# A sorting kernel's idle keys are carried between two buffers by SyncE's transfers instead of VectorE copies

### What does this kernel compute?

```python
def conv(x):                                   # x: (4, 64, 64, 256), normalised over channels
    x3 = x.reshape(4, 4096, 256)
    corr = einsum('bmf,bnf->bmn', x3, x3) / 256
    s = -sort(-corr, axis=-1)                  # 16384 rows of 4096 keys, descending
    return take(s, ranks, axis=-1)             # 256 ranks of each row
x = x + conv(_ln_c(x))
t = x.reshape(4, 4096, 256)
x = t + ffn(_ln_t(t))     # 1048576 edges of graph attention give each token's two experts of four;
                          # an expert is gelu(t @ W1 + b1) @ W2 + b2, of 512 hidden units
```

### Which lines change?

SyncE begins eight transfers per merge from one key buffer to the other (two sets of edges, two halves, two ends of a block), each once its half of the merge's first stage is written; VectorE waits for them where it waited for its own copies. SyncE's other transfers now stand at fixed places between these. ScalarE begins the stores of the table and of each expert's y, one half tick or two after its copy. In a later phase a semaphore per slot becomes one for all slots.

```diff
             if what in ("turn", "table"):
                 put(on_act, h + 2, r, what)
+                if what == "table":
+                    put(on_act, h + 4, r, "store table")
...
                 put(on_act, h + 1, r, ("out", what[1]))
+                put(on_act, h + 3, r, ("store", what[1]))
...
-            def store_y(i, e):
-                sp.wait_ge(y_copied, i * EXPERTS + (e + 1))
-                sp.dma_start(of(y_p[:, :, e], i), ys[:]).then_inc(y_out, 16)
+            def carry(i, p, which, h):
+
+                source, target = (keys[n % 2][:, h * M:(h + 1) * M] for n in (first_of(p), first_of(p) + 1))
+                sp.wait_ge(sorted_, (i * N_FULL + first_of(p)) * 2 + (h + 1))
+                for edge in range(2):
+                    sp.dma_start(edges_of(target, p, which)[:, :, edge, :], edges_of(source, p, which)[:, :, edge, :]
+                                 ).then_inc(carried[which][h], 16)
...
-            for _, what, of_what in sorted(due, key=lambda x: x[0]):
-                what(*of_what)
+            for i in range(PAIRS + 1):
+                for s, (p, k) in enumerate(STAGES[:N_FULL]):
+                    if i < PAIRS and p == k:
+                        for which, h in ((0, 0), (0, 1), (1, 0), (1, 1)):
+                            carry(i, p, which, h)
+                    if i > 0 and s == ADD_AT:
+                        store_x2(i - 1)
+                    if i > 0 and s == NORM_AT:
+                        load_x2(i - 1)
+                    if s == NORM_AT and (i + 2) % PAIRS_OF_IMAGE == 0 and (i + 2) // PAIRS_OF_IMAGE < IMAGES:
+                        load_image((i + 2) // PAIRS_OF_IMAGE)
...
-            def carry(source, target, to, p, which, i, s):
-
-                dve.wait_ge(sorted_, (i * N_FULL + (s + 1)) * 2)
-                nc.vector.tensor_copy(edges_of(target[:, 0:to], p, which),
-                                      edges_of(source[:, 0:to], p, which)).then_inc(carried, 1)
...
-                            if h == 0 and k in (p // 4, p // 16):
-                                dve.wait_ge(carried, i * N_CARRIED + carried_before(s))
+                            if k in (p // 4, p // 16):
+                                dve.wait_ge(carried[k == p // 16][h], (i * len(MERGES) + MERGES.index(p) + 1) * 32)
...
+            def store_y(i, e):
+                act.wait_ge(y_copied, i * EXPERTS + (e + 1))
+                act.dma_start(of(y_p[:, :, e], i), ys[:]).then_inc(y_out, 16)
```

More of the change, by code:

```diff
@@ L1441, in pool_rows @@
     fe_copied = [sem(f"fe_copied{s}") for s in range(SLOTS)]
-    sorted_, carried = sem("sorted"), sem("carried")
+    sorted_ = sem("sorted")
+    carried = [[sem(f"carried{which}{h}") for h in range(2)] for which in range(2)]
     tailed = sem("tailed")
@@ L1502, in load_x2 @@
                 sp.dma_start(x2[:], of(x_p, (i + 1) % PAIRS)).then_inc(resid_in, 16)
-            def store_table(i):
-                sp.wait_ge(tab_copied, i + 1)
-                sp.dma_start(of(tab_p, i), tab[:]).then_inc(tab_out, 16)
             sp.dma_start(b.xnt[:], b.hk_d[:, :, 0:M]).then_inc(hk_in, 16)
@@ L1700, in sparse @@
                     dve.wait_ge(sorted_, (i + 1) * 2 * N_FULL)
-                    dve.wait_ge(carried, (i + 1) * N_CARRIED)
                 else:
@@ L1770, in sort @@
                         last.then_inc(sorted_, 1)
[L1771 to L1774, removed]
                     if after_first and s == ADD_AT:
@@ L1844, in expert_out, with store_table @@
                 nc.scalar.activation(ys[:], psum[:, 6:8, 0:D], ACT.Copy).then_inc(y_copied, 1)
+            def store_table(i):
+                act.wait_ge(tab_copied, i + 1)
+                act.dma_start(of(tab_p, i), tab[:]).then_inc(tab_out, 16)
+            def store_y(i, e):
+                act.wait_ge(y_copied, i * EXPERTS + (e + 1))
+                act.dma_start(of(y_p[:, :, e], i), ys[:]).then_inc(y_out, 16)
             def ffn_piece(i, what):
@@ L1848, in ffn_piece @@
                     deviation(i)
+                elif what == "store table":
+                    store_table(i)
+                elif what[0] == "store":
+                    store_y(i, what[1])
                 elif what == "turn":
@@ L1881, in _ @@
                     expert_out(i, e)
+                    store_y(i, e)
         @block.gpsimd
@@ L1954, in segment_max @@
     got_in = of_slots("got_in")
-    spread_ready, turned = of_slots("spread_ready"), of_slots("turned")
+    spread_ready, turned = sem("max_spread_ready"), of_slots("turned")
     best_ready = [sem(f"max_best_ready{n}") for n in range(2)]
@@ L2018, in _ @@
                                             ALU.max).then_inc(best_ready[s % 2], 1)
-                    dve.wait_ge(spread_ready[s], i + 1)
+                    dve.wait_ge(spread_ready, (i + 1) * N + s)
                     dve.wait_ge(got_in[s], (i + 1) * (16 * EQ))
@@ L2031, in _ @@
             rounds = act.value_load(loops_i[0:1, 1:2], min_val=1, max_val=MOST)
+            act.sem_inc(spread_ready, N - 1)
             with act.Fori(0, rounds) as i:
@@ L2041, in _ @@
                                                         bias=got[s][:, q, h:h + 1], scale=MASKED)
-                    last.then_inc(spread_ready[s], 1)
+                    last.then_inc(spread_ready, 1)
         @block.tensor
@@ L2049, in _ @@
                 for s in R:
-                    pe.wait_ge(spread_ready[s], i + 1)
+                    pe.wait_ge(spread_ready, (i + 1) * N + s)
                     pe.wait_ge(best_ready[s % 2], i * (N // 2) + s // 2 if s >= 2 else i * (N // 2))
@@ L2065, in _ @@
                     pool.wait_ge(source_ready, i * N + (s + 1))
-                    pool.wait_ge(spread_ready[s], i)
+                    pool.wait_ge(spread_ready, i * N + s)
                     pool.wait_ge(store_out[s], i * 16)
```

### What does the profiler show before the change?

One profiled execution on the slowest core, in us unless ns is written; L12 is line 12 of the kernel. 1 busy time (PEld: TensorE's weight loads), 2 busy tenths in 40 slices (PEclk: granted clock), 3 DMA queues, 4 the chain that ended last, 5 costly groups with the idle time before them and its releaser, 6 DMA issues. The chain is left out here.

```text
span 25977.8 us, 619175 instructions
## 1 busy us (share of the span) xinstructions
PE 23098.4 (89%) x255215; PEld 10544.6 (41%) x255216; DVE 23898.1 (92%) x21685; ACT 20330.4 (78%) x26898; POOL 4007.8 (15%) x1536
## 2 busy tenths in 40 slices
PE   2688999999999999999999999999999999964583
PEld 1453344434434433443344334433433443423583
DVE  8883999999999999999999999999999999996535
ACT  1577888888888888888888888888888888856810
POOL 0002999990000000000000000000000000005600
PEclk6899999999999999999999999999999999986755
DMA  2000000000000000000000000000000000001104
GB/s 90 20 2 18 6 7 8 8 7 7 8 13 7 8 7 7 7 7 7 14 7 8 7 7 7 8 7 14 7 7 7 7 7 8 7 7 18 18 10 159
DMA packets 410197, 383.17 MB, mean 15 GB/s; under 512 B 185732, under 2 KB 367504, under 8 KB 405712
## 3 DMA queue, kind: packets, MB, share of 16 engines
q1 hardware_dynamic: 323362, 295.61, 3.6%
q0 software_dynamic: 49024, 10.52, 0.5%
q10 hardware_dynamic: 35120, 38.02, 0.4%
HBM read 188.29 MB, written 155.66 MB: 13 GB/s over the span
## 5 line engine op out<-in xcount | busy, mean ns | idle before, releaser
L1813 ACT ACTIVATE z<-psum 128x1024 f32<-128x1024 f32 x11286 | 11309.9, 1049 | 1170.7 <-PE psum L1557 1150.6
L1557 PE MATMUL psum<-z,net 32*32 32x512 f32 (+2 forms) x142272 | 10888.5, 600 | 174.4 <-issue 102.7
L1720 DVE TENSOR_TENSOR arena<-arena 128x1024 f32<-128x1024 f32 (+9 forms) x4906 | 10098.4, 2058 | 399.8 <-ACT arena L1809 395.8
L1721 DVE TENSOR_TENSOR arena<-arena 128x1024 f32<-128x1024 f32 (+9 forms) x4906 | 10094.9, 2058 | 0.0
L1557 PE MATMUL psum<-cst,net 32*32 32x512 f32 (+2 forms) x70720 | 6627.0, 601 | 65.5 <-issue 30.7
L1813 ACT ACTIVATE cst<-psum 128x1024 f32<-128x1024 f32 x5610 | 5917.5, 1055 | 44.7 <-PE psum L1557 40.3
L1557 PEld LDWEIGHTS psum<-z,net 32*32 32x32 f32 (+2 forms) x142272 | 2794.2, 112 | 6251.0 <-issue 6116.2
L2071 POOL DMA_INDIRECT arena<-table_d,arena x752 | 774.1, 1029 | 17939.3 <-DVE arena L1995 17732.1
L1901 POOL DMA_INDIRECT sorted_d<-word_s,place_s x768 | 3226.4, 4201 | 249.9 <-issue 232.2
L1557 PEld LDWEIGHTS psum<-cst,net 32*32 32x32 f32 (+2 forms) x70720 | 1694.0, 112 | 3360.7 <-issue 3161.8
L1551 PE MATMUL psum<-rows,arena 128*128 128x256 f32 x8192 | 1953.6, 393 | 152.4 <-ACT arena L1809 52.0
(11 more groups left out here) (252 smaller groups left out, 13171.9 us busy)
## 6 DMA issues: line engine op xcount, KB each, us to landing
y_d<-ys SPq DMA_DIRECT2D x256, 256.0 KB, 2.1
arena<-y_d SPq DMA_DIRECT2D x64, 1024.0 KB, 5.5
arena<-in_x SPq DMA_DIRECT2D x34, 512.0 KB, 5.1
x<-in_x SPq DMA_DIRECT2D x65, 256.0 KB
xnt_d<-arena SPq DMA_DIRECT2D x32, 512.0 KB, 3.1
hk_d<-arena SPq DMA_DIRECT2D x32, 512.0 KB, 4.3
arena<-hk_d SPq DMA_DIRECT2D x4, 4096.0 KB, 13.6
x_d<-x SPq DMA_DIRECT2D x64, 256.0 KB, 2.6
```

The lines of the kernel that those rows point to most:

```text
L1557: last = nc.tensor.matmul(bank[to:to + width, to_bank, :], b.net[rr, first:first + width], flat[rr, chunk * BANK:(chunk + 1) * BANK], star ...
L1720: nc.vector.tensor_tensor(hi_out, hi_in, lo_in, ALU.max)
L1721: return nc.vector.tensor_tensor(lo_out, hi_in, lo_in, ALU.min)
L1813: last = nc.scalar.activation(flat, bank, ACT.Abs)
```

### How fast was the old version?

| | |
|---|---|
| median of 3 runs | 25983.9 us (25977.49 to 25988.94) |
| profiled execution | 25979.5 us, span 25977.8 us |
| busy over the span | PE 89%, DVE 92%, ACT 78% |
| from 12000 to 16000 us of the span | PE busy 3893.60, DVE 3982.01, ACT 3466.71 us; PEclk 0.99 |
| DMA queue q1 over the span | 323362 packets, 295.61 MB, 3.6% of 16 engines |
| DVE in the merge of 512: second half of its first stage begins | 12078.82 us |
| DVE in that merge: first half of the stage at distance p // 4 begins | 12088.90 us |
| image load arena<-hk_d | 3 in 4000 to 22000 us, 14.2 us to landing |

### Did it help?

The kernel needs nearly the same time, 0.45% less.

The changed kernel takes 25872.35 us (25839.03 to 25878.56, 6 runs) against 25982.53 us for the kernel before on the same chip (6 runs). The ratio is 0.9955, with a 95% interval from 0.9942 to 0.9968: about 110 us less. The profiled execution is the quickest of the six, with a span of 25837.3 us, so its own difference of 140 us is somewhat larger than the median's.

The account below looks back on a forecast made before the run. Two nearly balanced chains bound the pooled phase, so VectorE could give back only what TensorE and ScalarE wait for it. 80 + 7 + 20 - 20, about 87 us less, gave 25897 us, between 25790 and 26000 us.

Parts of the forecast that it names:

- the gain is capped by the feeding engines: Pooled phase: TensorE and ScalarE feed VectorE, so of some 440 us freed only their waits for it come back.
- VectorE's waits for ScalarE before, read as 28 us: Pooled phase before the change: VectorE stands still for ScalarE 13 times, about 28 us in 18000 us.
- 80 us for the end of ScalarE's waits: Pooled phase: ScalarE's 68.1 us of waits for VectorE, scaled to some 21000 us, give a gain of 80 us.
- 20 us for the backlog: End of the pooled phase: VectorE's backlog when the last pair arrives gives perhaps 20 us.
- The last sort itself: The last pair's sort, which nothing overlaps, gives 7 us without VectorE's copies.
- 20 us charged for ScalarE's issues: Pooled phase: five more transfers a pair at 0.567 us, 181 us in all, mostly in idle time; 20 us charged.
- 24 us for the small packets of the merge of 256: Merge of 256: about 8000 packets at 46 ns over 16 engines take 24 us; VectorE should seldom wait.
- the strongest contrary case: Packets or issue take twice as long; VectorE waits 10 us per merge of 256, TensorE is delayed: 26250 us; slower: 0.13.
- Image loads hold up carries, and slack takes it up: Three times SyncE waits for an image load ahead of later carries; VectorE's new slack takes up most of it.
- 87 us net: Whole kernel: 80 + 7 + 20 - 20, about 87 us less; faster by over 0.2% with 0.64.

### Why was the prediction right, and which of its terms were not?

**The cause.** The kernel became 110 us faster (25982.53 to 25872.35 us) because TensorE and ScalarE hardly wait for VectorE any more, and because VectorE is less far behind when its last pair arrives. With VectorE's copies put back and all the rest of the change kept, the kernel took 0.9998 of the time before, and ScalarE's waits for VectorE were 64.6 us from 4000 to 22000 us; with the change they are 7.9 us. The copies had taken some 444 us of VectorE's time (about 1.73 us for the two of a merge, 256 times), and the kernel could use a quarter of it.

**That the gain is capped by the feeding engines: right.** The argument was that VectorE, although busiest at 3982 of 4000 us, could give back only what ScalarE waited for it. The same kernel without any copy, transfer or wait for the idle keys is only 141 us faster than before, not 444. With only the smaller copies moved, a third of the freed time, 89 us are there already. VectorE's waits for ScalarE before, read as 28 us, were 30 us with a third row. VectorE's idle time from 4000 to 22000 us rose from 80 us (18000 less 17920 busy) to 350 us (less 17650): the rest of the freed time became waits, not speed.

**80 us for the end of ScalarE's waits: near on one chip, too much on the other.** The stretch from the first to the last copy of sorted runs, in which TensorE and ScalarE produce, became 74 us shorter in the two profiles on one chip. On another chip it became 48 us shorter between the kernel with the copies put back and the one with a later image load, although there too ScalarE's waits fell from 64.6 to 2.7 us. TensorE, busy 20374 of the 20987 us of this stretch before, shows why. Its own waits for the copies of sorted runs were less than ScalarE's 76.6 us in that stretch: they fell from 52.0 to 6.3 us on the first chip and from 42.7 us to none on the other. Its busy time for the same number of matmuls, in which no gain was forecast, fell by 31 and by 13 us. The prediction thus priced all of ScalarE's waits, of which TensorE had stood still for a part only. It came near on the first chip through the 31 us that it had not counted, which was luck. Why the matmuls took less time stays open. The mean granted clock of the stretch rose from 0.99 to 1.00 on the first chip and was 0.99 in both profiles on the other.

**20 us for the backlog: too small by half.** This is the step that failed most. VectorE began its last sort 75.0 us after ScalarE's last copy of sorted runs, and with the change 31.9 us after it: 43 us less, and 50 us less on the other chip. The backlog can be read before: it is the time between the last copy into `fresh` and the first stage of the last sort. The prediction guessed its share instead. Not all of it goes, as 27.8 us were left even in the kernel that carries nothing. The last sort itself gave 7.1 us, as the two copies in each of its four merges said.

**20 us charged for ScalarE's issues: too much.** With ScalarE beginning the stores of the table and of y and VectorE copying as before, the median is 3 us off the kernel before, with an interval from 29 us less to 21 us more. The price was also taken from the wrong row: 0.567 us is the issue of the load of rows, while a y store takes 0.372 us on SyncE before and 0.378 us on ScalarE now. The Trainium skill ("DMA: Bandwidth & Descriptors", section "Issuing engines are not separate DMA queues") says that starting a transfer from another engine saves only the time that the sequencer needs to start it. This case agrees: with these stores moved and the copies left to VectorE, the time was 0.9998 of before.

**24 us for the small packets of the merge of 256: too long.** 46 ns a packet was the mean of SyncE's queue over the whole kernel before, where a packet had 914 B in the mean (295.61 MB in 323362 packets). Around the carries of the merge of 256 the queue moved 8592 packets of 214 B in the mean at 16.5 ns each, and they were done within 15 us, so VectorE waited for none of them. The term took the price of packets over four times as long. This also disposes of the strongest contrary case, 10 us of waiting in that merge of every pair: there are only two waits for carries in the 55 pairs from 4000 to 22000 us. (Its 26250 us was not worked out: 640 us of waiting less the 440 us freed is 200 us more, and 66 us were left for TensorE without a row.) The Trainium skill (same page, section "Why small descriptors are slow (HBM only)") says that transfers between two places in SBUF are spared the penalty of small descriptors. The trace does not bear that out: around the carries of three merges, nearly all of it from one key buffer to the other, the queue took 77 ns for a thousand bytes in packets of 214 B, 62 ns in packets of 372 B and 45 ns in packets of 1363 B.

**Image loads hold up carries, and slack takes it up: right.** SyncE waited for TensorE's last correlation ahead of an image load while VectorE needed the carries behind it: 28 us at the first image and 66.6 us at the second, and none at the third. With the load moved behind those carries the waits for transfers vanished, VectorE's waits for ScalarE rose to 331 us, and the time was 0.9958 of before against 0.9955.

The sum is 74 + 43 + 7 = 124 us in the two profiles on one chip and 48 + 50 + 7 = 105 us in the pair on the other, where 87 us net was forecast and 110 us measured. The backlog and the charge for ScalarE made the forecast too small by some 23 and 20 us, and ScalarE's waits made it too large by 6 us in the first pair and 32 us in the second. That the net came so near is in part luck; that it is a small part of VectorE's freed time is not.

### What carries over to other kernels?

Where two chains feed each other and both are near 98% busy, the price of work taken off one of them is what the other one waits for it, not the work's duration. Read those waits in both directions, and on the engine that sets the other chain's pace: on one chip TensorE had waited 43 us for the copies before which ScalarE had waited 67 us, and 48 us came back. A small part of the relief can give nearly all of the gain, as a third of it gave four fifths here. Add the lag of the relieved engine at the end of the phase, which is read as the time from the last input's arrival to the beginning of its last piece of work. An engine that now waits can take on delays for nothing: 95 us of waits for late transfers did not reach the end here. And a price per packet holds for packets of the same length only.

### What did the runs show of the hardware that was not expected?

A packet between two places of SBUF took longer the longer it was, but not in proportion: 16.5 ns at 214 B, 23 ns at 372 B and 61 ns at 1363 B, as means of SyncE's queue around the carries of three merges (in the first, one store of 256 KB is among them). VectorE went on at its pace beside the smallest: a stage of 128 x 2048 elements took 2.29 us just before these transfers began and 2.29 us while they ran.

The last part of the kernel, which the carries do not touch, differs between profiles: from the last pooled value to the end it took 2435.4 us in the kernel that carries nothing and 2468.6 us in the one with the later image load, on one chip. The mean granted clock over three stretches of 600 us, from the last copy of y on, was 0.71, 0.68 and 0.51 in the first and 0.69, 0.65 and 0.50 in the second, between the levels of 1.2 and 2.4 GHz and in the last stretch almost at the lower one. A difference of some 30 us between two single profiles of this kernel is therefore no evidence of a change ahead of that part.
